# Store addresses loaded once a group, unit loads issued singly, and x and the inverses moved, in a two-layer graph kernel

### What is the reference?

```python
edge_index = jnp.stack([src, dst])
x = _layernorm(x + _L0_gnn_ref(x, edge_index, W, b))
x = _layernorm(x + _L1_gnn_ref(x, edge_attr_64, edge_index, ...))

# L0
xw = X @ W
m = segment_sum(xw[nodes], hedges) * B_inv[:, None]
out = segment_sum(m[hedges], nodes) * D_inv[:, None] + b
return softmax(out, axis=1)

# L1
m_in = concatenate([x[src], edge_attr], axis=-1)
h = relu(m_in @ W1 + b1)
m = relu(h @ W2 + b2)
out = x + segment_sum(m, dst)
normed = (out - mu) * rsqrt(var + LN_EPS) * gamma + beta
return relu(normed) @ Wu + bu
```

### Which lines change?

`block_rows` no longer calls `value_load` for each store, which loads one register and checks its bounds. One `reg_load` brings the three row numbers of the next group into one of two sets of registers, at the start of the present group; the bounds are asserted without a check at run time. The loads of a unit (`unit_rows`) were issued together behind a group's evictions; now each is issued singly behind a chunk's evictions, two chunks apart, by a table `unit_loads`. The loads of the last units go ahead of the inverse degrees' way through memory, which SyncE issues after the third of them. x comes in pieces of four node tiles, two ahead of use, on two semaphores, in place of one transfer. VectorE waits for the inverses at its first logits, no longer ahead of the node loop.

```diff
@@ -10,6 +10,7 @@
 
 
 
+import collections
 from contextlib import ExitStack
 
 import concourse.bass as bass
@@ -359,7 +360,8 @@
 
         pool_const = sem("pool_const")
         cst = sem("cst")
-        ld_ga, ld_g, ld_dst, ld_src, ld_w, ld_x = (sem(s) for s in ("ld_ga", "ld_g", "ld_dst", "ld_src", "ld_w", "ld_x"))
+        ld_ga, ld_g, ld_dst, ld_src, ld_w = (sem(s) for s in ("ld_ga", "ld_g", "ld_dst", "ld_src", "ld_w"))
+        ld_x = sems("ld_x", 2)
         diag_a, wide_a, rows_made, lo_made, lo_out, ld_first, diag_c, wide_c, meta_made = (
             sem(s) for s in ("diag_a", "wide_a", "rows_made", "lo_made", "lo_out", "ld_first", "diag_c", "wide_c", "meta_made"))
         most_made, acc_cleared, rows_zero, m_zero = (sem(s) for s in ("most_made", "acc_cleared", "rows_zero", "m_zero"))
@@ -465,9 +467,17 @@
                                  zeros_h[0:n, 0:HALF].unsqueeze(1).to_broadcast([n, SRC // HALF, HALF]))
 
 
-        def unit_slot(i):
-
-            return max(ready_step(steps_of(i // UNITS)[-1]) + 1, unit_opens(i - 2) // KA if i >= 2 else 0)
+        def unit_loads():
+
+
+            turns = collections.defaultdict(list)
+            at = 0
+            for i in range((SB - 1) * UNITS):
+                at = max(at, KA * (ready_step(steps_of(i // UNITS)[-1]) + 2), unit_opens(i - 2) if i >= 2 else 0)
+                for l in range(loads_of(i // UNITS)):
+                    turns[min(at, KA * SLOTS - 1)].append((i, l))
+                    at = at + 2
+            return turns
 
         block = ctx.enter_context(nc.Block())
 
@@ -506,14 +516,23 @@
                     sp.dma_start(first_ix[0:first_rows(a), a:a + 1],
                                  lo_d[a * FT:a * FT + first_rows(a)].rearrange("(p o) -> p o", o=1)).then_inc(ld_first, 16)
 
+            at_rows = [[sp.alloc_register(f"row{h}_{k}") for k in range(KA)] for h in range(2)]
+
+            def load_rows(n):
+
+                sp.reg_load(at_rows[n % 2], row_i[0:1, n * KA:n * KA + KA])
+
             def block_rows(n):
+                if n + 1 < NA:
+                    load_rows(n + 1)
                 for k in range(KA):
                     q = n * KA + k
                     sp.wait_ge(a_ev, 2 * q + 2)
 
                     if n > 0:
                         sp.wait_ge(block_out[k], 16 * n)
-                    row = sp.value_load(row_i[0:1, q:q + 1], min_val=0, max_val=(KA * ROWS - WS + 1) * NJ)
+                    row = nc.s_assert_within(sp.snap(at_rows[n % 2][k]), 0, (KA * ROWS - WS + 1) * NJ,
+                                             skip_runtime_bounds_check_because=IN_RANGE)
                     sp.dma_start(counts_d[bass.ds(row, ZB), :], block_sb[n % RB][0:ZB, k, :]).then_inc(block_out[k], 16)
                 at = (CA if n == 0 else n * KA) * NJ
                 sp.dma_start(firsts_d[at:at + KA * NJ, :].rearrange("(k j) c -> j k c", j=NJ), block_sb[n % RB][ZB:ZC, :, :])\
@@ -537,6 +556,7 @@
 
             sp.wait_ge(rows_made, 1)
             sp.wait_ge(rows_zero, 16 * (4 + KA))
+            load_rows(0)
             for n in range(NA):
                 block_rows(n)
                 if n == 4:
@@ -546,11 +566,6 @@
                 if 8 <= n < 16:
                     sp.wait_ge(lo_out, 32)
                     first_index(n - 8)
-            sp.wait_ge(inv_made, 1)
-            with nc.allow_non_contiguous_dma(reason="a column of each tile of sources to a column of each tile of nodes"):
-                sp.dma_start(inv_d.rearrange("(t l) -> l t", l=TW), acc_h[:, :]).then_inc(inv_out, 16)
-                sp.wait_ge(inv_out, 16)
-                sp.dma_start(inv_v[:, :], inv_d[0:NPAD].rearrange("(t p) -> p t", p=P)).then_inc(ld_inv, 16)
 
             with flagged(sp):
 
@@ -571,6 +586,14 @@
                     sp.dma_start(mean_d[bass.ds(t * P, P), :], mean_x).then_inc(xw_m_out, 16)
                 sp.wait_ge(xw_done, 1)
 
+            def inverses():
+
+                sp.wait_ge(inv_made, 1)
+                with nc.allow_non_contiguous_dma(reason="a column of each tile of sources to a column of each tile of nodes"):
+                    sp.dma_start(inv_d.rearrange("(t l) -> l t", l=TW), acc_h[:, :]).then_inc(inv_out, 16)
+                    sp.wait_ge(inv_out, 16)
+                    sp.dma_start(inv_v[:, :], inv_d[0:NPAD].rearrange("(t p) -> p t", p=P)).then_inc(ld_inv, 16)
+
             def p_rows(b):
                 nt = node_tiles_of(b)
                 sp.wait_ge(x_pc, b + 1)
@@ -579,6 +602,8 @@
 
             for q in range(UNITS):
                 last_unit_rows((SB - 1) * UNITS + q)
+                if q == RC - 1:
+                    inverses()
                 if q >= 6:
                     p_rows(q - 6)
             for b in range(UNITS - 6, NB):
@@ -735,30 +760,38 @@
                     at = s * STRIDE + k * P
                     act.dma_start(m_d[at:at + P, :], step_tiles(k)[:, s, :, :].rearrange("p q f -> p (q f)")).then_inc(w_out, 16)
 
-            def unit_rows(i):
+            def unit_rows(i, l):
+
                 u, q = divmod(i, UNITS)
                 at, to = unit_cols(q)
-                if i >= RC:
+                steps = steps_of(u)
+                if l == 0 and i >= RC:
                     act.wait_ge(p_done, i - RC + 1)
-                if i == 0:
+                if i == 0 and l == 0:
 
                     act.wait_ge(most_made, 1)
                     act.wait_ge(meta_made, 1)
-                if q == 0:
+                if q == 0 and l == 0:
                     for s in range(KA):
-                        act.wait_ge(block_out[s], 16 * ready_step(steps_of(u)[-1]))
+                        act.wait_ge(block_out[s], 16 * ready_step(steps[-1]))
                     for h in range(RB):
-                        act.wait_ge(firsts_out[h], 16 * ((ready_step(steps_of(u)[-1]) + RB - 1 - h) // RB))
-                for h, k in enumerate(steps_of(u)):
+                        act.wait_ge(firsts_out[h], 16 * ((ready_step(steps[-1]) + RB - 1 - h) // RB))
+                if l < len(steps):
+                    k = steps[l]
                     of = count_rows.rearrange("(s r) c -> s r c", s=KA)[:, k * P:(k + 1) * P, at:to].rearrange("s p c -> p s c")
-                    act.dma_start(cnt[:, i % RC, KA * h:KA * h + KA, 0:to - at], of).then_inc(p_in[i % RC], 16)
-                for h, a in enumerate(firsts_of(u)):
-                    act.dma_start(cnt[0:first_rows(a), i % RC, KA * len(steps_of(u)) + h, 0:to - at],
-                                 first_counts[a * FT:a * FT + first_rows(a), at:to]).then_inc(p_in[i % RC], 16)
-
+                    act.dma_start(cnt[:, i % RC, KA * l:KA * l + KA, 0:to - at], of).then_inc(p_in[i % RC], 16)
+                else:
+                    a = firsts_of(u)[l - len(steps)]
+                    act.dma_start(cnt[0:first_rows(a), i % RC, KA * len(steps) + l - len(steps), 0:to - at],
+                                  first_counts[a * FT:a * FT + first_rows(a), at:to]).then_inc(p_in[i % RC], 16)
+
+            turns = unit_loads()
             for n in range(SLOTS):
-                for q in range(n * KA, min(n * KA + KA, CA)):
-                    block_halves(q)
+                for q in range(n * KA, n * KA + KA):
+                    if q < CA:
+                        block_halves(q)
+                    for i, l in turns[q]:
+                        unit_rows(i, l)
                 for k in range(KS):
                     if n == means_slot(k) + 1:
                         first_part(k)
@@ -766,9 +799,6 @@
                         second_part(k)
                     if n == means_slot(k) + 4:
                         mean_rows(k)
-                for i in range((SB - 1) * UNITS):
-                    if min(unit_slot(i), SLOTS - 1) == n:
-                        unit_rows(i)
 
 
             act.wait_ge(xw_done, 1)
@@ -777,7 +807,16 @@
                 act.wait_ge(block_out[s], 16 * NA)
             for h in range(RB):
                 act.wait_ge(firsts_out[h], 16 * ((NA + RB - 1 - h) // RB))
-            act.dma_start(x_sb[:, :, :], x.rearrange("(t p) f -> p t f", p=P)).then_inc(ld_x, 16)
+
+            def x_rows(b):
+
+                if b >= 2:
+                    act.wait_ge(ld_x[b % 2], 16 * (b // 2))
+                act.dma_start(x_sb[:, 4 * b:4 * b + node_tiles_of(b), :],
+                              x[4 * b * P:(4 * b + node_tiles_of(b)) * P, :].rearrange("(t p) f -> p t f", p=P)).then_inc(ld_x[b % 2], 16)
+
+            x_rows(0)
+            x_rows(1)
 
             def exps(b):
                 act.wait_ge(x_max, b + 1)
@@ -806,6 +845,8 @@
             for b in range(NB + 4):
                 if b < NB:
                     exps(b)
+                if b + 2 < NB:
+                    x_rows(b + 2)
                 if 0 <= b - 1 < NB:
                     stds(b - 1)
                 if 0 <= b - 2 < NB:
@@ -1531,17 +1572,17 @@
                 dve.wait_ge(block_out[s], 16 * NA)
             for h in range(RB):
```

(6 more changed lines are left out.)

### What does the profiler show before the change?

The page is one execution under the profiler, slowest core; times in us unless marked ns, Lnnn a source line. Parts: engine busy times, 40 slices in busy tenths (PEclk is TensorE's granted clock), DMA queues, the critical chain, the costliest instruction groups (busy, mean ns, idle before and its releaser), DMA issues.

```text
span 2779.9 us, 63920 instructions
## 1 busy us (share of the span) xinstructions
PE 2253.3 (81%) x19011; PEld 1778.3 (64%) x19012; DVE 1460.5 (53%) x4475; ACT 1300.4 (47%) x2673; POOL 1541.6 (55%) x1589
## 2 busy tenths in 40 slices
PE   2678788787888777888876997888988888898876
PEld 2666666665666556665563446777877777787764
DVE  6456455444545444555441554556665566565643
ACT  3444444444444444444440454555555555555545
POOL 4555555555555555555541007777777777777730
PEclk9998579688787987878878988999999999999998
DMA  9556566666666667666667524444444444444421
GB/s 225 148 160 183 158 193 195 182 191 184 199 199 188 188 179 202 192 188 189 186 198 176 162 94 136 129 131 131 132 133 130 130 132 131 131 134 130 132 55 47
DMA packets 350660, 438.06 MB, mean 158 GB/s; under 512 B 67821, under 2 KB 310476, under 8 KB 350246
## 3 DMA queue, kind: packets, MB, share of 16 engines
q1 hardware_dynamic: 191500, 190.18, 22.4%
q0 software_dynamic: 62992, 154.78, 21.5%
q10 hardware_dynamic: 95754, 88.02, 11.6%
HBM read 277.56 MB, written 155.23 MB: 156 GB/s over the span
## 4 chain that ended last, share of the span: by engine, by line
PE 24%; POOL 22%; DMA 20%; issue 12%; SPq 10%; ACT 8%; DVE 2%; ACTq 2%; DVEq 1%; POOLq 0%
POOL rows L673 22%; DMA firsts_d<-block_sb 11%; PE ps L966 8%; ACT block_sb L703 6%; PE ps L911 6%; DMA counts_d<-block_sb 5%; SPq L516 4%; SPq L517 3%; PE ps L924 3%; PE ps L1041 1%; DMA rows<-p_d,src_i 1%; DMA inv_d<-acc_h 1%; DMA counts_d<-zeros_b 1%; PE ps L1073 1%; PE ps L1095 1%
## 5 line engine op out<-in xcount | busy, mean ns | idle before, releaser
L634 POOL DMA_INDIRECT x_sb<-in_x,src_i x783 | 765.5, 978 | 667.8 <-PE ps L926 293.3
L703 ACT ACTIVATE block_sb<-ps 117x348 f16<-117x348 f32 x1566 | 620.2, 460 | 821.2 <-DMA counts_d<-block_sb 305.8
L673 POOL DMA_INDIRECT rows<-p_d,src_i x784 | 760.5, 970 | 395.2 <-issue 234.5
L911 PEld LDWEIGHTS ps<-low_hot,x_sb 128*117 128x117 bf16 x4698 | 474.2, 168 | 471.0 <-ACT block_sb L703 319.0
L911 PE MATMUL ps<-low_hot,x_sb 128*117 128x116 bf16 x4698 | 521.9, 255 | 305.8 <-ACT block_sb L703 291.8
L966 PE MATMUL ps<-cnt,m_parts 128*128 128x512 f16 (+3 forms) x2301 | 644.6, 405 | 24.2 <-DMA cnt<-firsts_d 24.2
L1367 DVE TENSOR_TENSOR acc<-acc,ps 128x26 f32 x783 | 111.2, 182 | 703.5 <-PE ps L926 417.5
L1095 PE MATMUL ps<-W_sb,hid 128*128 128x128 f32 x3136 | 387.5, 277 | 0.0
L1095 PEld LDWEIGHTS ps<-W_sb,hid 128*128 128x128 f32 x3136 | 371.9, 195 | 0.0
L924 PE MATMUL ps<-hot,x_sb 128*128 128x13 f32 x1566 | 339.5, 292 | 2.2 <-DVE acc L1367 2.2
L966 PEld LDWEIGHTS ps<-cnt,m_parts 128*128 128x128 bf16 (+1 forms) x2301 | 233.1, 122 | 162.0 <-issue 60.1
(11 more groups left out here) (159 smaller groups left out, 1882.6 us busy)
## 6 DMA issues: line engine op xcount, KB each, us to landing
counts_d<-block_sb SPq DMA_DIRECT2D x783, 146.8 KB
cnt<-counts_d ACTq DMA_DIRECT2D x180, 384.0 KB
ea<-in_edge_t SPq DMA_DIRECT2D x196, 128.0 KB
rows<-p_d,src_i POOLq DMA_INDIRECT x784
x_sb<-in_x,src_i POOLq DMA_INDIRECT x783
firsts_d<-block_sb SPq DMA_DIRECT2D x261, 36.7 KB
cnt<-counts_d SPq DMA_DIRECT2D x24, 384.0 KB
counts_d<-zeros_b SPq DMA_DIRECT2D x5, 1566.0 KB
```

Source lines behind the costliest of these rows:

```text
L634: pool.indirect_dma_start(rows_a[n % RA][:, k, :], None, x, bass.IndirectOffsetOnAxis(src_i[:, c:c + 1].bitcast(U32), 0))\
L673: pool.indirect_dma_start(rows[g % RING][:, c % K, :], None, p_d, bass.IndirectOffsetOnAxis(src_i[:, c:c + 1].bitcast(U32), 0))\
L703: act.activation(block_sb[n % RB][0:ZC, k, h * HALF:(h + 1) * HALF], ps[0:ZC, i % 3, 0:HALF], ACT.Copy)\
L911: last = pe.matmul(ps[0:ZC, i % 3, at:at + TW], z[n % RZ][:, k, c * ZC:(c + 1) * ZC], low_hot[n % RH][:, k, :], start=True, stop=True)
```

### How fast was the old version?

| | before |
|---|---|
| median of 3 runs | 2782.07 us (2780.66 to 2785.57) |
| the profiled execution | 2781.7 us, span 2779.9 us |
| busy: TensorE / VectorE / ScalarE / GpSimd | 81% / 53% / 47% / 55% |
| mean granted TensorE clock | 0.881 |
| chain of waits, lines of `block_rows` | SPq L516 4%, SPq L517 3% of the span; stores to `firsts_d` 11%, to `counts_d` 5% |

### What was predicted before the run?

SyncE was taken as tightest before; afterwards store landings plus issue, and TensorE in stretches. Groups 105 us less, unit loads 10 us, end about zero: 2782 - 115, near 2667 us; predicted 2672 us, range 2605 to 2740 us.

### Did it help?

Change in run time: -9.4%.

The changed kernel took 2519.16 us (median of 4 runs, 2512.97 to 2523.53) against 2781.36 us before, a ratio of 0.9057 (95% interval 0.9031 to 0.9083).

What follows compares the result with a forecast made beforehand.

Steps and rivals of the forecast that it cites:

- the row numbers: In the groups: load and check, about 0.8 us, leave the place between wait and store, three times a group; 105 us less.
- the pace after the change: In the groups: landing of the same store one group earlier, over 4 us and rising, plus issue; 5.0 us a group.
- A second step: In the groups: SyncE falls to about 2 us a group, with one load a group left ahead of the waits.
- A reading that was wrong: Between 600 and 1400 us: SyncE waited only 86.9 + 84.6 us; its own instructions took 628 us, 4.3 us a group.
- the chain's share: In the groups before the change: the chain of waits passes through the load line for 4% of the span, 111 us.
- The unit loads one by one: In the groups: single unit loads cut bursts in the queues and gaps between ScalarE's evictions; 10 us less.
- The end of the groups: After the groups: TensorE's 24.2 us wait goes, the inverses' 28.8 us transfer starts later; sum about zero, 8 us either way.

### Why the prediction had the direction right and the size wrong

**The main cause was the row numbers, as forecast.** The kernel's groups store three blocks each through SyncE, and each store waits for the landing of the same store one group earlier. Before, each store then loaded its row number and checked its bounds before it went out. With this part of the change alone the kernel took 2537.45 us, a ratio of 0.9131 to before (0.9108 to 0.9154), some 241 of the 262 us.

What the whole change took away is SyncE's own work. Before, SyncE waited 84.6 us for landings between 600 and 1400 us, in 146 groups: (800 - 84.6) / 146 is 4.90 us of its own instructions a group. In the changed kernel it waited 74.5 us between 500 and 1100 us, in 135 groups, which leaves 3.89 us. The difference of 1.01 us is as large as the fall of the pace, from 5.41 to 4.41 us a group. Two steps, both measured with the other parts of the change in place, show where it comes from; they need not add up to the 241 us:
- *Loads and checks moved ahead of the waits, about 113 us.* With all three loads and checks kept but put ahead of the group's waits, a group took 4.84 us, where it took 5.28 us with them behind the waits (in a kernel without the move of x and the inverses, which comes after the groups). Between 500 and 1100 us SyncE's waits fell from 0.29 to 0.08 us a group, and its own instructions from 5.07 to 4.80 us, since a load behind another is shorter (0.57 against 0.65 us in the mean there). What the place is worth without the shorter loads wasn't tried.
- *The checks, about 100 us.* With three loads left and the checks dropped, the time fell from 2622.88 to 2522.65 us, and SyncE's own instructions from 4.80 to 4.07 us a group; its waits rose from 0.08 to 0.47 us. In that step the numbers also came a group ahead and not at the head of their own group; both are ahead of the waits, so this is counted with the checks, and wasn't tried apart.

One load of three registers in place of three loads brought 3.5 us, within the runs' spread (2518.21 to 2526.41 us against 2512.97 to 2523.53), or 8 us by the ratios, whose intervals overlap.

The Trainium skill bears on the load itself ("DMA: Bandwidth & Descriptors", Latency and other measured facts): it gives a register load a floor of about 0.6 us. The trace of before, where it is called TENSOR_LOAD, has a median of 602 ns, but loads directly behind another took 0.27 to 0.36 us, below that floor, and a load of three registers 1.54 us; the measurement decides, and it is not a fixed price.

**The step that failed: the pace after the change.** The forecast let the landing of the former store set it: it took the landing, over 4 us, added the issue and a rise of the landings as transfers come closer, and came to 5.0 us a group. Measured were 4.41 us. The landings did rise, from 2.7 to 4.0 us in the middle of all stores between 500 and 1100 us, while the DMA share rose from 0.67 to 0.82. But the 4.18 us that the forecast started from was one late store in the chain of before, already as long as a landing became after the change, and counted from the start of the issue instruction. Rise and issue were added on top of it, and so counted twice. What the landings alone allow is seen in a kernel without any load of row numbers (it computes made-up rows, so its output is not the reference's): 314 of its 420 stores between 500 and 1100 us waited for a landing, and a group took 4.20 us, not 5.0. 261 groups times the missing 0.6 us are 154 us, which is the whole miss of 147 us and a little more.

**A second step was wrong the other way:** SyncE was said to fall to about 2 us of instructions a group, so that landings alone would set the pace. It fell to 3.89 us. These rows of the changed kernel's chain bound a group without a pause, 3.65 us:

```profile
702.32 1.55 SPq L523
...
705.97 1.47 SPq L523
```

The load of three registers took 1.54 us in the middle; three single loads behind the waits had taken 0.60 us each, 1.81 us. "One load a group" thus took away little, and the checks with their gaps were most of what went. In the changed kernel 125 of 403 stores waited for a landing between 500 and 1100 us; the others were held by SyncE's own instructions, since their evictions had ended more than 5 us earlier. Without any load SyncE had 2.24 us a group, near what was forecast, and the kernel took 2468.0 us. Had SyncE fallen so far in the changed kernel, the forecast of 5.0 us would have missed by 0.8 us and not by 0.6: the two errors offset in part, by luck.

**A reading that was wrong:** the forecast counted 86.9 us of the 800 us before as waiting for ScalarE's evictions and so put SyncE's own work at 4.3 us a group. It was 4.90 us of the 5.48 us a group of that stretch, since every store in that stretch started more than 7 us after its eviction had ended. That SyncE was the tightest engine was right, and more so than the forecast said.

**What the chain's share was worth.** The load line stood for 4% of the chain, 111 us, close to the 105 us that were forecast for the groups; that line holds the checks too, and the change of the row numbers brought 241 us. The chain also ran through ScalarE, which takes a buffer again only when earlier stores have landed. For landings, ScalarE waited 185.8 + 98.0 us between 600 and 1400 us before, 35% of the time, and 91.7 + 70.0 us between 500 and 1100 us after, 27%; the first terms are these rows:

```profile
ACT block_sb L703 <- DMA counts_d<-block_sb: 185.8, 57, 8.9
```

```profile
ACT block_sb L728 <- DMA counts_d<-block_sb: 91.7, 59, 3.8
```

TensorE, which waits for ScalarE there, had a granted clock of 0.92 and 0.95 in the stretches from 500 to 1000 us, where it had 0.78 and 0.84, and 106 us less busy time over the kernel. No kernel here keeps the pace and changes the clock, so whether the clock has a share of its own in the gain is not shown.

**The unit loads one by one** were put at 10 us. Alone they brought 36 us (ratio 0.9871, 0.9847 to 0.9895), and SyncE's wait for former stores fell from 84.6 to 41.5 us in 800. On top of the row numbers a group went only from 4.48 to 4.41 us, 19 us.

**The end of the groups** was put at zero, 8 us either way. The way from the last store of a group to the edge stage's first gather was 190.2 us before and 189.4 us after. TensorE's wait of 24.2 us fell to 5.5 us, and 14.9 us came back three units later, since SyncE, which issues the unit loads, waits 26.6 us in order for the inverses' store. The wait before wasn't the inverses' alone: their store had landed at 1511.1 us, but the issue of the first two loads of a unit behind them then took 14.4 us, from 1512.9 to 1527.4 us, while the single transfer of x (16.1 us from 1510.2 us) and the inverses' way back (17.1 us from 1511.1 us) ran. Moving x and the inverses alone gave a ratio of 0.9966 (0.9950 to 0.9983). Why it gains 9 us alone and shows none in the whole is open; the profiles of single executions of the other kernels have this stretch between 184 and 197 us.

### What carries over to other kernels?

Where a store must wait for an earlier one to land, add up all that the queue's sequencer does between that wait and the issue, and move it ahead of the wait: here 0.95 us became 0.20 us. Then add up the sequencer's instructions in a whole turn of the loop, which no busy time shows: a bounds check of a quarter of a microsecond, gaps included, cost 100 us in 783 uses. The new period is at least the longer of two times, the landing with what is left beside it and the sequencer's own instructions; here they were near each other (4.2 and 3.9 us), and the period came out above both (4.4 us). Take the landing from many stores, since the chain of waits picks out the late ones. And before a row of waits is subtracted as idle time, look whether the thing waited for had not ended long before.

### What did the runs show of the hardware?

- A register load has no fixed price: 0.78 and 0.66 us for the first behind a store's issue, 0.27 to 0.36 us for those behind another load, 0.87 us at least and 1.54 us in the middle for three registers at once. One load of three was thus no faster than three loads (1.26 us in one stretch; 2519.16 against 2522.65 us for the kernel).
- The landings of the 147 KB stores rose from 2.7 to 4.0 us in the middle (500 to 1100 us) as the groups came closer and the DMA share went from 0.67 to 0.82.
- The transfer of the inverses (6,380 elements of four bytes, each by itself) took 28.8 us among ScalarE's unit loads (154 GB/s in all) and 26.6 us with few transfers beside it (64 GB/s in all): what else ran made little of it, by one transfer each.
